# Selective scan: the copy of B for the next state goes ahead of the two exponentials

### What is the reference?

```python
deltaA = jnp.exp(jnp.einsum('bld,dn->bldn', delta, A))
deltaBu = jnp.einsum('bld,bln,bld->bldn', delta, B, u)
def step(h, inp):
    dA, dBu, Ct = inp
    h = dA * h + dBu
    y = jnp.einsum('bdn,bn->bd', h, Ct)
    return (h, y)
...
y = y + u * D        # then y * silu(res), and the output projection
```

### What was edited?

In ScalarE's list the copy of B for state n + 1 moves from behind the two exponentials of state n to a place ahead of them. For the last state of a batch it is the copy for state 0 of the next batch. The instructions, their buffers and their semaphores stay as they are.

```diff
             def batch(b, u, first, after=True):
                 for n in range(NS):
+                    if n + 1 < NS:
+                        keep_b(b, n + 1, first)
+                    elif after:
+                        keep_b(b + 1, 0, False)
                     if n == 0:
                         act.wait_ge(dl_done, b + 1)
                     for c in range(NC):
...
                         nc.scalar.activation(p_da[:, c], dl[:, u, c], ACT.Exp,
                                              scale=R["A_neg"][:, c, n:n + 1]).then_inc(da_done, 1)
-                    if n + 1 < NS:
-                        keep_b(b, n + 1, first)
-                    elif after:
-                        keep_b(b + 1, 0, False)
                     if n >= 1 and on_pool(n - 1):
                         keep_c(b, n - 1, first)
```

### Where does the old version spend its time?

One profiled execution on the slowest core, in us unless ns is written; L12 is line 12 of the kernel. 1 busy time (PEld: TensorE's weight loads), 2 busy tenths in 40 slices (PEclk: granted clock), 3 DMA queues, 4 the chain that ended last, 5 costly groups with the idle time before them and its releaser, 6 DMA issues. The chain is left out here.

```text
span 1695.8 us, 22204 instructions
## 1 busy us (share of the span) xinstructions
PE 1280.9 (76%) x5850; PEld 634.3 (37%) x5892; DVE 1218.0 (72%) x2132; ACT 845.9 (50%) x1287; POOL 773.5 (46%) x674
## 2 busy tenths in 40 slices
PE   4669695999899996898077875987467767777775
PEld 2445221222222221898044444962123223332232
DVE  6768674777777760454476762649799999999996
ACT  3433163666566675787021221448665555555553
POOL 4221107752000000000788335017698888888884
PEclk9789797999999998899577887999799999989999
DMA  3540086332112100344222152221000000000001
GB/s 107 172 105 9 4 245 180 87 84 53 35 38 46 39 9 20 110 133 112 78 69 68 61 160 68 76 65 29 11 1 0 1 1 1 1 0 0 0 1 50
DMA packets 131335, 98.70 MB, mean 58 GB/s; under 512 B 26409, under 2 KB 119035, under 8 KB 129659
## 3 DMA queue, kind: packets, MB, share of 16 engines
q1 hardware_dynamic: 123051, 80.85, 17.5%
q0 software_dynamic: 8192, 16.79, 3.5%
HBM read 48.89 MB, written 40.24 MB: 53 GB/s over the span
## 5 line engine op out<-in xcount | busy, mean ns | idle before, releaser
L635 DVE TENSOR_REDUCE nmax_sb<-p_s 128x1 f32<-128x512 f32 x448 | 286.0, 686 | 118.0 <-PE p_s L496 115.4
L1790 POOL TENSOR_TENSOR y_dbu<-y_du,y_bs 128x512 f32<-128x512 f32 x256 | 321.1, 1278 | 60.2 <-ACT y_bs L1870 59.3
L612 ACT ACTIVATE pr<-p_st 128x1024 f32<-128x1024 f32 x256 | 251.4, 1026 | 151.6 <-PE p_st L518 150.1
L1925 DVE TENSOR_TENSOR_SCAN y_h<-y_p_da,y_dbu 128x512 f32<-128x512 f32 x256 | 299.1, 1208 | 18.5 <-POOL y_dbu L1790 16.1
L1823 PE MATMUL y_p_y<-y_hc,ident_sb 128*128 128x512 f32 x512 | 267.4, 640 | 27.8 <-DVE y_yz L1943 16.2
L1885 ACT ACTIVATE y_p_da<-y_dl,A_neg_sb 128x512 f32<-128x512 f32 x256 | 177.0, 692 | 197.4 <-DVE y_h L1925 197.3
L496 PE MATMUL p_s<-ks_sb,qs_sb 96*128 96x512 bf16 x448 | 181.0, 404 | 23.5 <-DVE nmax_sb L635 20.6
L518 PE MATMUL p_st<-qs_sb,ks_sb 128*128 128x512 bf16 x471 | 163.4, 387 | 27.4 <-DMA qs_sb<-max_rows 19.0
L1823 PEld LDWEIGHTS y_p_y<-y_hc,ident_sb 128*128 128x128 f32 x512 | 98.3, 201 | 126.1 <-issue 63.9
L468 POOL TENSOR_TENSOR acc_sb<-acc_sb,att 128x512 f32<-128x512 f32 (+1 forms) x8 | 10.2, 1270 | 280.3 <-DMA att<-heads_out 280.3
L529 PE MATMUL p_o<-pr,va 128*32 128x512 f32 x1024 | 137.6, 609 | 0.4 <-ACT pr L612 0.4
(11 more groups left out here) (282 smaller groups left out, 2158.5 us busy)
## 6 DMA issues: line engine op xcount, KB each, us to landing
a_table<-zeros SPq DMA_DIRECT2D x1, 7168.0 KB, 27.5
axs<-a_table SPq DMA_DIRECT2D x28, 256.0 KB, 3.0
a_answers<-ay SPq DMA_DIRECT2D x28, 256.0 KB, 2.4
bw_sb<-in_L_ffn_gate_up_proj SPq DMA_DIRECT2D x1, 4096.0 KB, 13.7
q_parts<-qk_p SPq DMA_DIRECT2D x8, 384.0 KB, 2.6
k_parts<-qk_p SPq DMA_DIRECT2D x8, 384.0 KB, 3.3
qs_sb<-q_parts SPq DMA_DIRECT2D x16, 192.0 KB
ks_sb<-k_parts SPq DMA_DIRECT2D x16, 192.0 KB
```

Of the source, the lines that this page charges most:

```text
L612: nc.scalar.activation(pr[:, w % 2, 2 * x:2 * x + 2], p_st[:, x], ACT.Exp).then_inc(exp_done, 1)
L635: nc.vector.tensor_reduce(nmax[:, t, h:h + 1], p_s[:, n % 2], AX.X, ALU.max, negate=True).then_inc(max_done, 1)
L1790: nc.gpsimd.tensor_tensor(dbu[:, n % 2, c], du[:, u, c], bs[:, n % 2], ALU.mult).then_inc(dbu_done, 1)
L1925: nc.vector.tensor_tensor_scan(h[:, n % 4, c], p_da[:, c], dbu[:, n % 2, c], 0.0, ALU.mult, ALU.add).then_inc(h_done, 1)
```

### What were the times without the change?

| What | Value |
|---|---|
| Time, median of 3 runs (lowest to highest) | 1700.23 us (1699.5 to 1706.39) |
| Profiled execution, its own time | 1697.52 us |
| Its span | 1695.8 us |
| VectorE (DVE) busy, whole span | 1218.0 us (72%) |
| TensorE (PE) busy | 1280.9 us (76%) |
| ScalarE (ACT) busy | 845.9 us (50%) |
| GpSimd (POOL) busy | 773.5 us (46%) |
| Idle of GpSimd before dbu (L1790), for the copy `bs` | 59.3 us |
| One exponential (L1885) | 692 ns |
| Idle of ScalarE before them, for the scan | 197.3 us |

### What was expected?

The prediction took VectorE to bound the scan stage. Saved dbu waits of 16.1 us less 3.4 us for late exponentials gave 12.7 us; taking 12 from 1700.2 gave 1688 us, range 1683.5 to 1698.

### Did it help?

Run time went up by 0.72%.

The kernel became slower: 1712.58 us (median of 6 runs, 1710.26 to 1715.57) against 1699.95 us, a ratio of 1.0072 with a 95% interval of 1.0057 to 1.0086. The profiled execution after took 1711.53 us (span 1709.8), the one before 1697.52 us. Of these 14.0 us the scan stage has 11.7: from its first instruction on VectorE (du of batch 0) to the start of the last scan it took 463.6 us before (1211.5 to 1675.1) and 475.3 us after (1214.8 to 1690.1). The stage began 3.3 us later, where nothing was changed, and what follows it was 1.0 us shorter. In the other runs' profiles the stage began between 1210.9 and 1215.9 us, so some us of this kind come and go by themselves.

What follows compares the result with a forecast made beforehand.

Steps and rivals of the forecast that it cites:

- what ended last for the scans: Scan stage: nearly all idle time of VectorE's scans is 16.1 us waiting for GpSimd's dbu, which should vanish.
- The step before it: GpSimd, idle 0.93 us at one step for the copy of B, gets 0.9 us or more ahead per step.
- the cost of exponentials behind the spread of B: Where the output projection holds TensorE, a scan is 0.5 us late, once for each of 7 batches: 3.4 us.
- The fear written down as the strongest way to a slower kernel: Exponentials late in all 128 steps, 0.2 us each: 25.6 us against 16.1 saved, about 1710 us; chance of slower 0.06.
- the sum: Scan stage: 16.1 us of dbu waits saved less 3.4 us of late exponentials, 12.7 us, taken as 12.
- the expected gain: Whole kernel: 12 us taken off 1700.2 us, giving 1688 us.

### Why was the prediction wrong?

**The main cause.** The change cost 12.6 us because VectorE's own product du = delta * u, 1024 elements per partition with both inputs in SBUF, was held off by GpSimd's products, which now stood ready without a pause where du falls: 30.8 us for its eight instructions after, 12.4 before. With GpSimd held by a further wait until du was made, and all else as changed, du took 1.2 us each and the kernel 1697.5 us; with the copy of B moved ahead for three states next to du alone, du took 28.1 us in all and the kernel 1712.9 us.

**Right: what ended last for the scans, and that the change removes it.** The waits of VectorE's scans for GpSimd's product dbu were forecast to vanish, 16.1 us; they fell from 16.1 to 1.0. The step before it, that the change takes GpSimd's idle time away, holds less well: for the copies of B GpSimd stood 59.3 us before and 54.1 after, and another 27.0 us for scans.

**Right: the cost of exponentials behind the spread of B.** An exponential that now stands behind TensorE's spread of B was forecast to come 0.5 us late behind each output projection, 3.4 us in all. The scans' waits for exponentials are 0.42 us in the place looked at, and 6.7 us in all; 3.7 of these are the one wait at the start of the stage, 2.4 before, so 3.0 us are new behind it and 1.3 at the start. The fear written down as the strongest way to a slower kernel, exponentials late in all steps, did not come true, although the kernel came out near the time named for it (1710 us): the right number for a wrong reason, which is luck.

**Wrong: the sum ended there.** "Sum: 16.1 - 3.4 = 12.7 us", waits saved less exponentials come late, takes VectorE's busy time as fixed and looks at its idle time alone. The step that failed is the unspoken one, that GpSimd can get ahead at no cost to VectorE. The terms that were left out are du, 30.8 - 12.4 = 18.4 us, and the gates' products with g, again two inputs in SBUF, 26.2 - 20.1 = 6.1 us. With them the account is: waits for dbu -15.1, waits for exponentials +4.3, du +18.4, gates +6.1, scans and products with C -2.8, together +10.9 us, against 11.7 us by which the stage grew in the profiled runs and 12.6 in the medians.

**What the trace before could have told.** Three pairs of lines in the kernel before, each time the same instruction, first without the other engine's reads of SBUF in its way and then with them:

```profile
1211.52 1.23 DVE L1915 TENSOR_TENSOR y_du<-delta_sb,u_sb 128x1024 f32<-128x1024 f32 x1 [6.09 <-PEq L1561]
1425.73 1.62 DVE L1915 TENSOR_TENSOR y_du<-delta_sb,u_sb 128x1024 f32 x1
1412.00 2.49 POOL L1781 TENSOR_TENSOR y_hc<-y_h,y_cs 128x512 f32<-128x512 f32 x2
1426.23 3.46 POOL L1781 TENSOR_TENSOR y_hc<-y_h,y_cs 128x512 f32<-128x512 f32 x2
1682.32 1.29 DVE L1947 TENSOR_TENSOR y_yz<-y_yz,g_sb 128x512 f32<-128x512 f32 x2
1396.35 2.69 DVE L1947 TENSOR_TENSOR y_yz<-y_yz,g_sb 128x512 f32<-128x512 f32 x2
```

The first du and the last gate were made while GpSimd stood still. Where du met GpSimd's product with C, both took longer, though no wait is shown at either; and the gates' products took twice as long in the middle of the stage as at its end. So the kernel before already paid for such meetings. The products that read one input from PSUM give the contrast: they took 0.67 us before, after and in every run. The Trainium skill has this in "SBUF — State Buffer", section "Who interferes with whom": "A DVE instruction with two SBUF inputs contends with a GpSimd instruction that reads SBUF". This case's traces agree, with 1.20 us for du where GpSimd was held and 4.6 where it was not, and no slowing of the instructions with an input in PSUM.

**With the added collisions taken out, most of the expected gain is there.** With the copies for states 2, 3, 10 and 11 left behind the exponentials and the twelve others ahead, du and the gates took what they took before (12.5 and 20.1 us), and the kernel took 1691.0 us, 0.9947 of the time before (0.9931 to 0.9964).

### What carries over to other kernels?

Moving or removing a pause of an engine off the critical path changes what the critical engine runs into: before counting the saved waits, list the critical engine's instructions with both inputs in SBUF and see where GpSimd will be when they start. Such a loss stands in busy time, not in waits; compare the mean time of the same untouched instruction before and after, and look for one that grew. Where an instruction is hit, a wait that holds GpSimd back for it can be cheaper than the collision: here, at the place looked at, 2.86 us of GpSimd standing bought 3.4 us of VectorE and cost 0.7 us of a later wait.

### What did the runs show of the hardware that was not expected?

A VectorE instruction that waits for GpSimd can be passed by GpSimd's next instructions. In the changed kernel du arrived at 1431.49, while the second half of GpSimd's product with C ran; that ended at 1432.55, and both halves of dbu for state 12 (1432.48 to 1434.99) still went in front. With only the copies for states 10 and 11 moved ahead, GpSimd paused 0.45 us after the product with C; du got in there and took 2.1 us. The same page of the Trainium skill, "SBUF — State Buffer", says in section "SBUF: two separate sides" that whichever of the two starts first "gets the pair for the whole instruction; the other fully blocks". The traces agree that du blocks, but they show it blocked for three GpSimd instructions on end.

It does not always lose. In the kernel before, du was let in between two GpSimd instructions that followed each other without a pause, and in the changed kernel one du of eight took only 1.81 us in such a place. Those du had arrived 0.5 to 0.8 us behind the start of a GpSimd instruction, and those that lost 0.1 to 0.2 us behind one. But the time of arrival alone does not decide it. With the copies for states 10, 11 and 12 moved ahead, the last du arrived 0.07 us behind the start of the product with C's second half (1618.11) and was let in when that ended, without a pause of GpSimd; it was dbu that took longer:

```profile
1616.88 2.50 POOL L1781 TENSOR_TENSOR y_hc<-y_h,y_cs 128x512 f32<-128x512 f32 x2
...
1618.18 2.28 DVE L1922 TENSOR_TENSOR y_du<-delta_sb,u_sb 128x1024 f32<-128x1024 f32 x1
...
1619.33 3.47 POOL L1790 TENSOR_TENSOR y_dbu<-y_du,y_bs 128x512 f32<-128x512 f32 x2
```

And in the changed kernel a gate's product that arrived at 1585.03, 0.78 us behind the start of a GpSimd instruction (1584.25), was passed by both halves of dbu: the pair of gates took 4.08 us there, and 1.29 with GpSimd standing. What decides it was not isolated and stays open.
